# Grouping the value products of a cross-attention into twelve rounds per batch, with eight exponential buffers and a packed value tile

**Trace summary.** One profiled execution on the slowest core, in us unless ns is written; L12 is line 12 of the kernel. 1 busy time (PEld: TensorE's weight loads), 2 busy tenths in 40 slices (PEclk: granted clock), 3 DMA queues, 4 the chain that ended last, 5 costly groups with the idle time before them and its releaser, 6 DMA issues. The chain is left out here.

```text
span 2280.9 us, 49691 instructions
## 1 busy us (share of the span) xinstructions
PE 1988.5 (87%) x13882; PEld 1375.4 (60%) x13883; DVE 1799.8 (79%) x3954; ACT 1347.5 (59%) x2667; POOL 877.0 (38%) x1324
## 2 busy tenths in 40 slices
PE   3566656665999999999999999999999999995997
PEld 2454545453666666666666666666666666663665
DVE  6999999987787777877877878778777787774554
ACT  3554444441666666666666666666666666662554
POOL 3555555564143244333432433334323343341222
PEclk8878787775999999999999999999999999995999
DMA  6400000003111121110211121202111112122100
GB/s 232 182 1 0 0 0 1 0 0 72 22 40 41 26 53 32 35 38 22 53 32 35 40 45 31 42 22 53 32 35 38 37 38 43 24 53 51 28 26 21
DMA packets 67877, 89.74 MB, mean 39 GB/s; under 512 B 41279, under 2 KB 54092, under 8 KB 67838
## 3 DMA queue, kind: packets, MB, share of 16 engines
q1 hardware_dynamic: 65502, 84.93, 15.6%
q0 software_dynamic: 2336, 4.35, 0.6%
HBM read 19.16 MB, written 21.71 MB: 18 GB/s over the span
## 5 line engine op out<-in xcount | busy, mean ns | idle before, releaser
L1570 DVE TENSOR_REDUCE mx<-ps_m 128x1 f32<-128x400 f32 (+1 forms) x2093 | 1076.2, 566 | 320.0 <-PE ps_m L1390 317.9
L1521 ACT ACTIVATE pT<-ps_s 128x512 f32<-128x512 f32 (+1 forms) x1664 | 862.0, 601 | 339.2 <-PE ps_s L1433 301.0
L1390 PE MATMUL ps_m<-stack,qblk 96*128 96x400 f32 (+1 forms) x2093 | 766.0, 375 | 12.8 <-DVE mx L1570 5.1
L1433 PE MATMUL ps_s<-qblk,stack 97*128 97x512 f32 (+1 forms) x1664 | 687.8, 413 | 12.5 <-ACT pT L1521 12.4
L1390 PEld LDWEIGHTS ps_m<-stack,qblk 96*128 96x128 f32 x2093 | 395.5, 191 | 210.6 <-DVE mx L1570 160.4
L1402 PE MATMUL ps_o<-pT,V 128*32 128x256 f32 (+1 forms) x6672 | 447.1, 385 | 0.0
L1433 PEld LDWEIGHTS ps_s<-qblk,stack 97*128 97x128 f32 (+1 forms) x1664 | 308.7, 186 | 128.5 <-ACT pT L1521 70.6
L1262 POOL TENSOR_TENSOR qblk<-stack,own 96x1024 fp32r<-96x1024 f32 x68 | 128.8, 1894 | 429.4 <-DMA stack<-parts 224.5
L1402 PEld LDWEIGHTS ps_o<-pT,V 128*32 128x32 f32 (+1 forms) x6672 | 174.3, 109 | 153.5 <-ACT pT L1521 52.4
L1255 POOL TENSOR_TENSOR parts<-kq,unit_col 128x1601 fp32r<-128x1601 f32 (+1 forms) x32 | 55.4, 1731 | 392.1 <-ACT kq L1473 390.9
L376 POOL TENSOR_TENSOR dB<-du,b_sb 128x1024 f32<-128x1024 f32 x56 | 172.7, 3084 | 74.0 <-ACT b_sb L574 65.8
(11 more groups left out here) (312 smaller groups left out, 2191.4 us busy)
## 6 DMA issues: line engine op xcount, KB each, us to landing
stack<-parts SPq DMA_DIRECT2D x136, 232.1 KB, 3.4
x_slots<-zero SPq DMA_DIRECT2D x32, 516.0 KB, 15.6
stack<-parts SPq DMA_DIRECT2D x68, 200.1 KB, 2.7
keys<-in_ctx_dram SPq DMA_DIRECT2D x18, 384.0 KB
w<-in_L_ffn_w_dram SPq DMA_DIRECT2D x8, 512.0 KB, 7.3
xt<-x_slots SPq DMA_DIRECT2D x40, 64.5 KB, 1.8
stack<-parts SPq DMA_DIRECT2D x68, 32.0 KB, 2.3
w<-in_L_ffn_w_dram SPq DMA_DIRECT2D x8, 256.0 KB, 4.6
```

The source lines that it names most:

```text
L1390: pe.matmul(ps_m[:, m_buf(w), 0:cols], qblk[0:SR, g, head, P * tile:P * tile + P], stack[0:SR, g, k0:k0 + cols], start=True, stop=True).th ...
L1433: pe.matmul(ps_s[0:r, half % 3, :, :], stack[0:SR + 1, g, P * kt:P * kt + r], qblk[0:SR + 1, g, 2 * i:2 * i + 2, :], start=True, stop=True ...
L1521: act.activation(pT[0:r, step % (2 * PAIRED), 2 * i:2 * i + 2, :], ps_s[0:r, half % 3, :, :], ACT.Exp, scale=DK ** -0.5).then_inc(S["exps" ...
L1570: dve.reduce_max(mx[:, par, u // 4, quarter:quarter + 1], ps_m[:, m_buf(w), 0:QUARTER[quarter][1]], AX.X).then_inc(S["reduced"], 1)
```

**Old kernel.**

- median of 3 runs: 2289.84 us (2289.16 to 2290.79)
- profiled execution, its own time: 2285.05 us
- its span in the profile: 2280.9 us
- TensorE busy, 900 to 1100 us of the span: 197.38 of 200 us, granted clock 1.00
- VectorE busy, the same stretch: 156.66 us
- ScalarE busy, the same stretch: 135.79 us
- GpSimd busy, the same stretch: 77.73 us
- value products, whole span: 6672 matmuls, 447.1 us busy

**Task.**

```python
def _L0_xattn_ref(q, k, v, Wq, bq, Wk, bk, Wv, bv, Wo, bo):
    HEADS = 16; D_K = D_MODEL // HEADS            # 128 // 16 = 8
    qh = (q @ Wq + bq).reshape(B, LQ, HEADS, D_K).transpose(0, 2, 1, 3)
    kh = (k @ Wk + bk).reshape(B, LKV, HEADS, D_K).transpose(0, 2, 1, 3)
    vh = (v @ Wv + bv).reshape(B, LKV, HEADS, D_K).transpose(0, 2, 1, 3)
    scores = jnp.einsum('bhqd,bhkd->bhqk', qh, kh) * scale
    attn = jax.nn.softmax(scores, axis=-1)
    out = jnp.einsum('bhqk,bhkd->bhqd', attn, vh)
    concat = out.transpose(0, 2, 1, 3).reshape(B, LQ, D_MODEL)
    return concat @ Wo + bo
...
    x = _layernorm(x + _L0_xattn_ref(x, ctx_512, ctx_512, ...), axis=-1)
```

**Modification.** The value products no longer come in each of the 26 turns but in 12 of them, four or five steps at a time, named by `PHASES` (turn: first step, end). `pT` has eight places instead of four; `PT_SLOT` names the place of each step, and ScalarE waits for the products of the step that last used the place. The value tile `V` is packed: nine columns per head instead of 32. A product still loads 32 columns from the start of its head; the 23 behind its own nine belong to the heads that follow (zeros behind the last), and what they give in `ps_o` is not read. For that the first product of a group waits until the values of the next group are spread as well. The credits of the semaphores follow the longer lag. The number and the size of all products, maxima and exponentials is the same, and the units are dealt to the turns as before.

```diff
--- before.py
+++ after.py
@@ -1030,18 +1030,27 @@
 COST = [STEP_COST + (SUMS_COST if s else 0) + (ROUND_COST[ROUNDS[s][0]] if s in ROUNDS else 0) for s in range(STEPS)]
 
 
-PAIRED = 2
+LAG = 4
+PV_CREDIT = 8
+PT_SLOTS = 8
+PT_SLOT = (0, 1, 2, 3, 4, 5, 0, 1, 2, 3, 0, 1, 4, 5, 6, 7, 0, 1, 2, 3, 0, 4, 5, 6, 0, 1,
+           2, 3, 0, 1, 4, 5, 0, 1, 2, 3, 0, 1, 4, 5, 6, 7, 0, 1, 2, 3, 0, 4, 5, 6, 2, 3)
+PHASES = {0: (-LAG, 0), 2: (0, 4), 4: (4, 8), 7: (8, 13), 9: (13, 17), 11: (17, 21), 13: (21, 26), 15: (26, 30),
+          17: (30, 34), 20: (34, 39), 22: (39, 43), 24: (43, 48)}
+VC = DK + 1
+VW = H * VC + 32 - VC
 
 
 def attended(t):
 
 
-    due = [2 * t - 2, 2 * t - 1]
-    if due[1] % KT == 0 and due[1] > 0:
-        due = due[:1]
-    if due[0] % KT == 1 and due[0] > 1:
-        due = [due[0] - 1] + due
-    return due
+    return range(*PHASES.get(t, (0, 0)))
+
+
+def pt_before(s):
+
+
+    return next(p for p in range(s - 1, s - 1 - STEPS, -1) if PT_SLOT[p % STEPS] == PT_SLOT[s])
 
 
 def units_at(s):
@@ -1083,8 +1092,8 @@
         own = sb("own", [SR, HG, 1])
         unit_col = sb("unit_col", [P, 1])
         vn = sb("vn", [P, KT, P])
-        V = sb("V", [P, KT, H, 32])
-        pT = sb("pT", [P, 2 * PAIRED, HG, L])
+        V = sb("V", [P, KT, VW])
+        pT = sb("pT", [P, PT_SLOTS, HG, L])
         mx = sb("mx", [P, 2, 2 * HG, 4])
         neg = sb("neg", [P, 2, 2 * HG])
         negT = sb("negT", [2 * HG, P], F32R)
@@ -1117,6 +1126,7 @@
 
         CREDIT = 2
         CREDIT3 = 3
+        EXP_CREDIT = 8
         LN_STEPS, END_AT = 10, 6
         HALVES = 2 * STEPS
 
@@ -1127,7 +1137,7 @@
 
         def pv_done(b, s):
 
-            return b * STEPS + s + 1 + CREDIT + PAIRED
+            return b * STEPS + s + 1 + PV_CREDIT + LAG
 
         def o_done(b, g):
 
@@ -1264,12 +1274,11 @@
                 pool.wait_ge(S["qblk_ready"], count)
 
             def spread_v(g, count):
-                heads = slice(HG * g, HG * g + HG)
                 cols = slice(32 * g, 32 * g + 32)
                 b_v = bv[:, cols].rearrange("p (h d) -> p h d", d=DK)
                 for t0, t1, p in ((0, KT - 1, P), (KT - 1, KT, KR)):
                     for t in range(t0, t1):
-                        pool.tensor_tensor(out=V[0:p, t, heads, 0:DK], in0=vn[0:p, t, cols].rearrange("p (h d) -> p h d", d=DK),
+                        pool.tensor_tensor(out=V[0:p, t, VC * HG * g:VC * HG * (g + 1)].rearrange("p (h c) -> p h c", c=VC)[:, :, 0:DK], in0=vn[0:p, t, cols].rearrange("p (h d) -> p h d", d=DK),
                                            in1=b_v[0:p], op=ALU.add).then_inc(S["v_ready"], 1)
                 pool.wait_ge(S["v_ready"], count)
 
@@ -1316,7 +1325,7 @@
             pe.wait_ge(S["w_in"], 16 * N_W)
             pe.wait_ge(S["small_done"], 1)
             pe.wait_ge(pre.sems["router_in"], 16)
-            pe.sem_inc(S["pv"], CREDIT)
+            pe.sem_inc(S["pv"], PV_CREDIT)
 
             def bank_round(kind, n, rounds, b):
 
@@ -1395,11 +1404,11 @@
                 s = KT * g + kt
                 r = P if kt < KT - 1 else KR
                 if kt == 0:
-                    pe.wait_ge(S["v_ready"], b * (4 * KT) + KT * (g + 1))
+                    pe.wait_ge(S["v_ready"], b * (4 * KT) + KT * min(g + 2, G4))
                     pe.wait_ge(S["o_copied"], o_done(b, g - 1))
-                pe.wait_ge(S["exps"], b * HALVES + 2 * s + 2 + CREDIT3)
+                pe.wait_ge(S["exps"], b * HALVES + 2 * s + 2 + EXP_CREDIT)
                 for h in range(HG):
-                    last = pe.matmul(ps_o[32 * h:32 * h + 32, g % 2, :], V[0:r, kt, HG * g + h, :], pT[0:r, s % (2 * PAIRED), h, :],
+                    last = pe.matmul(ps_o[32 * h:32 * h + 32, g % 2, :], V[0:r, kt, VC * (HG * g + h):VC * (HG * g + h) + 32], pT[0:r, PT_SLOT[s % STEPS], h, :],
                                      start=(kt == 0), stop=(kt == KT - 1))
                 last.then_inc(S["pv"], 1)
 
@@ -1412,7 +1421,7 @@
                     bank_round("max", 0, first_round("max", 0), None)
             pe.wait_ge(S["v_ready"], 4 * KT)
             for h in range(HG):
-                pe.matmul(ps_o[32 * h:32 * h + 32, 1, :], V[:, 0, 3 * HG + h, :], pT[:, 0, h, :], start=True, stop=False)
+                pe.matmul(ps_o[32 * h:32 * h + 32, 1, :], V[:, 0, VC * (3 * HG + h):VC * (3 * HG + h) + 32], pT[:, 0, h, :], start=True, stop=False)
 
             def pair_rounds(s, b):
 
@@ -1429,7 +1438,7 @@
                         r = P if kt < KT - 1 else KR
                         if kt == 0 and i == 0:
                             pe.wait_ge(S["row_in"], b * (16 * G4) + 16 * (g + 1))
-                        pe.wait_ge(S["exps"], released(b, HALVES, half))
+                        pe.wait_ge(S["exps"], released(b, HALVES, half) + EXP_CREDIT - CREDIT3)
                         pe.matmul(ps_s[0:r, half % 3, :, :], stack[0:SR + 1, g, P * kt:P * kt + r],
                                   qblk[0:SR + 1, g, 2 * i:2 * i + 2, :], start=True, stop=True).then_inc(S["scores"], 1)
                         if todo:
@@ -1443,7 +1452,7 @@
                     for w in todo:
                         unit(w, b)
                     pair_rounds(2 * t + 1, b)
-            for step in attended(0):
+            for step in range(-LAG, 0):
                 attend(NB - 1, G4 - 1, KT + step)
             for kind, n in ORDER[:3]:
                 bank_round(kind, n, round_of(NB, kind, n), NB)
@@ -1452,7 +1461,7 @@
         def _(act):
             act.preload_act_table_set("natural_log_exp_and_others")
             act.wait_ge(S["w_in"], 16 * N_W)
-            act.sem_inc(S["exps"], CREDIT3)
+            act.sem_inc(S["exps"], EXP_CREDIT)
             act.sem_inc(S["o_copied"], CREDIT)
 
             def drain(kind, n, rounds, b):
@@ -1516,9 +1525,9 @@
                         kt = step % KT
                         r = P if kt < KT - 1 else KR
                         if i == 0:
-                            act.wait_ge(S["pv"], pv_done(b, step - 2 * PAIRED))
+                            act.wait_ge(S["pv"], pv_done(b, pt_before(step)))
                         act.wait_ge(S["scores"], b * HALVES + half + 1)
-                        act.activation(pT[0:r, step % (2 * PAIRED), 2 * i:2 * i + 2, :], ps_s[0:r, half % 3, :, :], ACT.Exp,
+                        act.activation(pT[0:r, PT_SLOT[step], 2 * i:2 * i + 2, :], ps_s[0:r, half % 3, :, :], ACT.Exp,
                                        scale=DK ** -0.5).then_inc(S["exps"], 1)
                     pair_drain(2 * t, b)
                     for step in attended(t):
@@ -1535,7 +1544,7 @@
         @block.vector
         def _(dve):
             dve.memset(unit_col[:, :], 1.0).then_inc(S["small_done"], 1)
-            dve.memset(V[:, :, :, :].rearrange("p t h c -> p (t h c)"), 0.0).then_inc(S["zero_done"], 1)
+            dve.memset(V[:, :, :].rearrange("p t c -> p (t c)"), 0.0).then_inc(S["zero_done"], 1)
             dve.memset(oS[:, :], 1.0)
             dve.memset(X[:, 0:PAD, :], 0.0)
             dve.wait_ge(S["w_in"], 16 * N_W)
@@ -1543,7 +1552,7 @@
             dve.wait_ge(S["w_split"], 1)
             dve.tensor_tensor(out=w_kv[:, :, 1, :], in0=w_raw[:, :, :], in1=w_kv[:, :, 0, :].bitcast(F32), op=ALU.subtract).then_inc(S["w_split"], 1)
             dve.wait_ge(S["zero_done"], 1)
-            dve.memset(V[:, :, :, DK:DK + 1], 1.0)
+            dve.memset(V[:, :, 0:H * VC].rearrange("p t (h c) -> p t h c", c=VC)[:, :, :, DK:VC], 1.0)
             for g in range(G4):
                 dve.memset(stack[SR:SR + 1, g, 0:LK].bitcast(F32), 1.0)
             dve.sem_inc(S["reduced"], CREDIT3)
```

**After the run.** Change in run time: +1.6%.

The change makes the kernel slower: 2325.28 us median (2325.04 to 2329.76) against 2290.32 us (2289.16 to 2293.94) for the kernel before, run beside it; the ratio is 1.0155, 95% interval 1.0137 to 1.0172. The forecast was 2234 us.

What follows compares the result with a forecast made beforehand. It took TensorE to bound the attention loop: 2289.8 us, minus 76 for 14 fewer blocks per batch (14 x 16 x 0.34), plus 20 for waits given back, made 2234 us, range 2206 to 2270.

Steps and rivals of the forecast that it cites:

- TensorE is the bound, so what its stream loses comes off the end: Attention loop: TensorE, busy 197.38 of 200 us, bounds the time; fewer blocks of value products win at most 76 us.
- Each block costs 0.34 us of its own: TensorE's stream: going into and out of value products costs 0.34 us per block, besides 0.43 us per step.
- the term for waits given back: Loop: TensorE catches up with VectorE near the end of block-free stretches, returning about 1.2 us per batch, 20 us in all.
- three full buffers: During a block of 2.1 or 2.5 us, three buffers of maxima give VectorE only 3 x 0.57 = 1.7 us of work.
- The 0.57 us that it took for each maximum: Between blocks VectorE needs 0.57 us per unit while TensorE makes one every 0.41 us.
- the packed tile and the longer wait for values are off the path: Packed value tile and the wait for one more group of values: claimed off the path, with no time in the sum.
- The eight places: Eight places of pT: claimed to keep ScalarE free of the value products, with no time in the sum.
- The way to the other side that it named: VectorE's and ScalarE's idle time in long blocks makes them the bound; TensorE stalls 6 us per batch, 2310 us; slower 0.07.

**Why the prediction was wrong.**

**The outcome and its cause.** Twelve blocks of value products per batch instead of 26 do save TensorE 14 x 0.34 = 4.76 us per batch, but the change adds 6.93 us of waiting, and the kernel goes from 2290.32 to 2325.28 us. The cause is that the blocks also paced the other engines. The loop has 26 turns per batch, each with about five units of scores of which VectorE takes the maxima. While a block holds TensorE, VectorE runs dry (up to 2.2 us at a time, 1.4 before). A short turn that lost its block gives out five units in about 2.1 us, while VectorE needs 2.5 us for their maxima, and TensorE waits for it in the turn behind. About 3.1 us per batch of the new waits are VectorE's: with half of the columns of its maxima left out in both kernels, the change takes 0.93 us per batch off instead of adding 2.16, and goes from 35 us slower to 10.8 us faster (2255.71 to 2244.92, one run each). The exponentials are another 0.3 us. About 2.8 us are another matter: in five turns the block stood between two small rounds that share one PSUM bank, and covered the time in which ScalarE or VectorE emptied it (0.6 us for the values). With half of the columns of maxima and exponentials left out, these 2.8 us stayed; moving the first of the two rounds ahead took 2.0 of them away (0.6 came back in other turns) and made the change 38.8 us faster than the kernel before with the same work left out (2205.15 against 2243.91). The two costs overlap: with the full work the same move gave only 0.49 us per batch (2320.07 us).

**"TensorE is the bound, so what its stream loses comes off the end" was half true.** It was busy for 197 of 200 us, but its stream had waits in it already: with half of the columns of maxima and exponentials left out, the old kernel's loop went from 92.07 to 89.54 us per batch. A busy share of 98% hid 2.5 us of waiting per batch.

**"Each block costs 0.34 us of its own" was right.** In turns without waits the time moved as 0.43 us per step and 0.34 us per block say, to 0.02 us (in one turn that lost its two steps and its block, 3.27 to 2.08 us where 2.07 was worked out). The Trainium skill has a rule that bears on this, in TensorEngine Tiling (Array Packing), section Key Properties: changing the tiling mode, and not just the tile, drains TensorE. The value products use 32 columns of the array each, scores and units all of it. The trace agrees in that a price of 0.34 us comes once per block, however long; it doesn't show a drain apart from the rest of that price.

**The failed step is the term for waits given back: 1.2 us per batch was forecast, 6.93 were measured.** The prediction had the mechanism of VectorE's part (a block that lasts longer than VectorE's work, then units that come faster than their maxima), but put 1.2 us on it without working it out. It gave VectorE three full buffers, 1.7 us of work, when a block starts. In the trace VectorE has 0.5 to 1.0 us left at that point: in the block of five steps at 1010.24 us it is dry after 0.88 us and stays so for 1.90 us. After that, five maxima (2.5 us) meet one turn that hands out their units in 2.08 us. The 0.57 us that it took for each maximum erred the other way: five in a row take 2.50 us, as each starts before the last has ended. The second part, the bank of the rounds, wasn't in the sum at all: it asked what the block costs, and not what stands on either side of it. By the runs, 3.1 us of the 6.93 are VectorE's, 0.3 ScalarE's, 2.8 lie in the five turns with two rounds, and 0.8 in other turns.

**That the packed tile and the longer wait for values are off the path was right** within the loop: with these kept and the products back in all turns the kernel took 2291.7 us, 0.1% more than before. The eight places do keep ScalarE free of the products: its exponentials waited 34.6 us for them in the loop before, and no such wait is listed after.

**The way to the other side that it named came near in size, in part by luck.** It put 6 us of stalls per batch and 2310 us on VectorE and ScalarE becoming the bound; 6.93 us and 2325 us were measured. But only about half of these waits are those two engines being behind; the others lie mostly in the turns with two rounds, which the prediction didn't name. The outcome, 1.55% slower, is clear of the noise but within the 2% that count as the same; to that it gave 0.03, and 0.07 to slower. Together that was far too low, with three buffers and 78% and 68% of busy time beside a bound at 98%.

**A second reading was wrong too,** that the blocks are too long for the buffers. With sixteen blocks, twelve of them of three steps and by that reckoning (1.6 us) shorter than the work in three full buffers (1.7 us), the kernel still took 2314.86 us; a turn behind one without a block lost the same 0.64 us with three steps as with four. Evenness counts, not the length alone.

**What stays open.** Even with half of the columns of maxima and exponentials left out and the rounds apart, 2.15 us per batch of added waiting remain, of which 0.62 is in the turn where TensorE waits for GpSimd's split of the keys. The runs with work left out are single runs; halving the columns only shortens a maximum from 0.57 to 0.37 us, so VectorE's share may be larger than 3.1 us. Whether dealing fewer units to the turns without a block would keep the saving with the full work wasn't tried.

**What to carry to other kernels.**

Before work is bunched on the busiest engine, set the work of each stretch between two bunches, turn by turn, against what the engines that it feeds need for it; a mean over the batch says too little when three buffers are all there is. Look also at what stood on both sides of the work that is moved away: it may have covered the emptying of a buffer that both neighbours use. And price a stream from start to start: of the 6.93 us per batch of new waits only about 2.5 were gaps between matmuls; the rest were starts that came late, some by 0.06 us, and weight loads held up.

**What the runs showed of the hardware.**

A block of value products costs TensorE the same price on top of its steps at every length seen. From its start to the next matmul's it takes 1.00 us for 16 products, 1.43 for 24, 1.87 for 32 and 2.29 for 40, which is 0.43 us for four heads of one key tile, plus 0.14 in the block; 0.20 more are around it. Loading weights from a tile packed at nine columns per head, with windows of 32 columns that overlap, costs nothing that can be seen (92.10 against 92.07 us per batch). Maxima in a row overlap: each lasts 0.57 us, and five take 2.50, one every 0.48. TensorE's busy time doesn't show the saving: it stayed at 1988.5 us before and 1989.6 after, for spans of 2280.9 and 2321.4, though the value products' own fell by 44.6 us (the matmuls of the units are shown as longer, 384 ns each against 375).
